# Scaled values of the token shift moved into the gated values' buffer, and four copy places for output and key groups

## The edit

In blocks 0 to 5 (`w < 6`) the scaled values of the token shift are written as float32 into `opb`, the buffer that holds the gated values of V until their transposes have left it, instead of into places 2 and 3 of `tmp`. All four places of `tmp` then serve O and F in turn (place `k % 4` instead of `k % 2`). The waits follow: a copy waits for the reader of four groups before instead of two, the first `mixk` waits until the transposes have read `opb`, and R's first two copies wait for all eight squares of F instead of for the last `mixr`. Blocks 6 and 7 stay as they were.

```diff
@@ -555,8 +555,14 @@
 
         return (0, 512) if w < 7 else ((0, 384) if part == 0 else (384, 512))
 
-    def tmix(hf):
-        return tb(2 + hf).rearrange("p (m c) -> p m c", m=4)
+    def tmix(w, hf):
+
+        t = opb[:, hf * 1024:(hf + 1) * 1024].bitcast(F32) if w < 6 else tb(2 + hf)
+        return t.rearrange("p (m c) -> p m c", m=4)
+
+    def ob(w, k):
+
+        return tb(k % 4) if w < 6 else tb(k % 2)
 
     def mu3(o, hf):
         return cols[:, o + 4 * hf:o + 4 * hf + 4].unsqueeze(2).to_broadcast([128, 4, 128])
@@ -861,21 +867,25 @@
                     k = 2 * c + b
                     if k < 2 and a == 7:
                         e.wait_ge(s_fin, 56)
+                    elif k < 4 and a < 6:
+                        e.wait_ge(s_vp, 8 * a + k + 5)
                     elif k < 2:
                         e.wait_ge(s_vp, 8 * (a + 1))
                     else:
-                        e.wait_ge(s_oa, 8 * a + k - 1)
+                        e.wait_ge(s_oa, 8 * a + k - (3 if a < 6 else 1))
                     e.wait_ge(s_grp, g + 1)
-                    e.activation(tb(k % 2), pacc[g % 2][:, :], AF.Copy).then_inc(BF[g % 2], 1)
+                    e.activation(ob(a, k), pacc[g % 2][:, :], AF.Copy).then_inc(BF[g % 2], 1)
                 elif what == "F":
                     k = 8 * c + b
-                    if k < 2:
+                    if k < 4 and a < 6:
+                        e.wait_ge(s_oa, 8 * a + k + 5)
+                    elif k < 2:
                         e.wait_ge(s_oa, 8 * (a + 1) if a < 7 else 62)
                     else:
-                        e.wait_ge(s_ka, 8 * a + k - 1)
+                        e.wait_ge(s_ka, 8 * a + k - (3 if a < 6 else 1))
                     e.wait_ge(s_grp, g + 1)
                     f0, f1 = f_cols(a, c)
-                    e.activation(tb(b % 2)[:, 0:f1 - f0], pacc[g % 2][:, 0:f1 - f0], AF.Relu,
+                    e.activation(ob(a, k)[:, 0:f1 - f0], pacc[g % 2][:, 0:f1 - f0], AF.Relu,
                                  scale=RT_HALF).then_inc(BF[g % 2], 1)
                 elif what == "G" and b == 0 and a < 7:
                     n = 4 * a + c
@@ -891,9 +901,9 @@
                         e.wait_ge(s_xr7, 4)
                     elif k >= 4:
                         e.wait_ge(s_fin, 8 * a + k - 3)
-                    elif k < 2:
-                        e.wait_ge(s_xr, 8 * (a + 1))
                     else:
+                        if k < 2 and a == 6:
+                            e.wait_ge(s_xr, 8 * (a + 1))
                         e.wait_ge(s_ka, 8 * (a + 1))
                     e.wait_ge(s_grp, g + 1)
                     e.activation(tr(k) if a < 7 else v7(k), pacc[g % 2][:, :], AF.Tanh, scale=0.5).then_inc(BF[g % 2], 1)
@@ -982,15 +992,18 @@
                 for hf in range(2):
                     k = 8 * w + 2 * lt + hf
                     e.wait_ge(s_d, k + 1)
+                    if lt == 0 and hf == 0 and w < 6:
+                        for c in range(4):
+                            e.wait_ge(s_opt[c], 32 * (w + 1))
                     if lt > 0 and w < 7:
                         e.wait_ge(s_xk, k - 1)
                     elif lt > 0:
                         e.wait_ge(s_xr, k - 1)
-                    e.tensor_tensor(tmix(hf), tile3(xrT, hf, lt), mu3(16, hf), op=OP.mult).then_inc(s_m, 1)
+                    e.tensor_tensor(tmix(w, hf), tile3(xrT, hf, lt), mu3(16, hf), op=OP.mult).then_inc(s_m, 1)
                 for hf in range(2):
                     k = 8 * w + 2 * lt + hf
                     e.wait_ge(s_m, 16 * w + (2 if w < 7 else 4) * lt + hf + 1)
-                    e.tensor_tensor(tile3(xkT, hf, lt), tmix(hf), h2(hf, lt, -1), op=OP.add).then_inc(s_xk, 1)
+                    e.tensor_tensor(tile3(xkT, hf, lt), tmix(w, hf), h2(hf, lt, -1), op=OP.add).then_inc(s_xk, 1)
             elif kind == "mixr" and (item[1] < 7 or item[2] < 2):
                 _, w, lt = item
                 for hf in range(2):
@@ -1001,10 +1014,10 @@
                         e.wait_ge(s_xr, k - 1)
                     else:
                         e.wait_ge(s_xk, 8 * w + 7 + hf)
-                    e.tensor_tensor(tmix(hf), tile3(xrT, hf, lt), mu3(24, hf), op=OP.mult).then_inc(s_m, 1)
+                    e.tensor_tensor(tmix(w, hf), tile3(xrT, hf, lt), mu3(24, hf), op=OP.mult).then_inc(s_m, 1)
                 for hf in range(2):
                     e.wait_ge(s_m, 16 * w + (8 + 2 * lt if w < 7 else 2 + 4 * lt) + hf + 1)
-                    e.tensor_tensor(tile3(xrT, hf, lt), tmix(hf), h2(hf, lt, -1), op=OP.add).then_inc(s_xr, 1)
+                    e.tensor_tensor(tile3(xrT, hf, lt), tmix(w, hf), h2(hf, lt, -1), op=OP.add).then_inc(s_xr, 1)
                 if lt == 3:
                     e.wait_ge(s_xr, 8 * (w + 1))
                     first = bass.AP(h2T, 15, [[8 * 528, 128], [528, 8]])
@@ -1020,6 +1033,8 @@
                     k = 4 * b + c
                     if k == 0:
                         e.wait_ge(s_al, 2 * a + 2)
+                        if a > 0:
+                            e.wait_ge(s_xr, 8 * a)
                     e.wait_ge(*ev(g))
                     n = 8 * a + k
                     if n >= 4:
@@ -1035,13 +1050,13 @@
                         e.wait_ge(s_x[x_cnt[("xload", a, c)][0]], 16 * x_cnt[("xload", a, c)][1])
                     e.wait_ge(*ev(g))
                     xh = xr_[c][:, b * 512:(b + 1) * 512]
-                    e.tensor_tensor(xh, tb((2 * c + b) % 2), xh, op=OP.add).then_inc(s_oa, 1)
+                    e.tensor_tensor(xh, ob(a, 2 * c + b), xh, op=OP.add).then_inc(s_oa, 1)
                 elif what == "F":
                     e.wait_ge(*ev(g))
                     if b == 0 and c == 0:
                         e.wait_ge(s_grp, gno[("O", a, 1, 3) if a < 7 else ("G", 6, 1, 3)] + 1)
                     f0, f1 = f_cols(a, c)
-                    t = tb(b % 2)[:, 0:f1 - f0]
+                    t = ob(a, 8 * c + b)[:, 0:f1 - f0]
                     e.tensor_tensor(optT[:, b * 512 + f0:b * 512 + f1], t, t, op=OP.mult).then_inc(s_ka, 1)
                 elif what == "G" and a < 7:
                     k = 4 * b + c
```

## The program it belongs to

```python
x_proj = (x @ w_in.T + b_in).reshape(b, l, h, -1)         # x: layernorm of the input, 16 x 2048 x 1024
q, k, v = jnp.split(x_proj, 3, axis=-1)                   # 16 heads of 64
att = jnp.einsum('blhd,bmhd->blmh', q, k) * scale
att = jax.nn.softmax(att, axis=2)
opt = jnp.einsum('blmh,blhd->blhd', att, v).reshape(b, l, d)   # att summed over m, times v
x = x + opt @ w_out.T + b_out
...
xr = mu_r * x + (1.0 - mu_r) * x_prev                     # x: layernorm, x_prev: one token earlier
xk = mu_k * x + (1.0 - mu_k) * x_prev
r = jax.nn.sigmoid(jnp.einsum('btc,dc->btd', xr, W_r))
k = jnp.einsum('btc,dc->btd', xk, W_k)
k_act = jnp.square(jax.nn.relu(k))
out = r * jnp.einsum('btc,dc->btd', k_act, W_v)           # added to x
```

## The kernel as it stood

| what | value |
|---|---|
| time, median of 3 runs | 1562.53 us (1560.11 to 1565.36) |
| profiled execution, slowest core: span | 1559.5 us (all cores 1550.6 to 1559.5) |
| the profiled execution's own time | not given apart from its span |
| ScalarE (ACT) busy | 1327.9 us, 85% |
| VectorE (DVE) busy | 1385.6 us, 89% |
| TensorE (PE) busy | 1319.6 us, 85% |
| GpSimd (POOL) busy | 753.3 us, 48% |
| mean granted TensorE clock by core | 0.955 to 0.960 of full speed |

### Its profile

How to read it: one execution, slowest core, us unless ns; L and a number is a source line. 1 busy time by engine, 2 the same in 40 slices (tenths; PEclk the granted TensorE clock), 3 DMA queues, 4 the chain that set the end, 5 groups by cost and what they waited for, 6 DMA issues and landing times.

```text
span 1559.5 us, 25960 instructions; the slowest of 8 cores (1550.6 to 1559.5 us)
## 1 busy us (share of the span) xinstructions
PE 1319.6 (85%) x6396; PEld 452.0 (29%) x6396; DVE 1385.6 (89%) x2338; ACT 1327.9 (85%) x1515; POOL 753.3 (48%) x840
## 2 busy tenths in 40 slices
PE   3676769889898899779998799888997899889858
PEld 2221223223232233223332233222332233223224
DVE  5699989899999899998988799998999899898974
ACT  4788989889899899889989799888998899888842
POOL 3211102596137751496134942496326941497582
PEclk9887889999999999999999999999999999999979
DMA  8998366686844354512763145512653135233632
GB/s 239 194 164 168 81 142 148 134 141 145 248 119 136 82 175 143 136 34 79 238 144 82 54 142 174 111 62 88 211 134 82 55 132 179 82 98 106 209 116 81
DMA packets 156116, 206.23 MB, mean 132 GB/s; under 512 B 123139, under 2 KB 123139, under 8 KB 143110
## 3 DMA queue, kind: packets, MB, share of 16 engines
q1 hardware_dynamic: 154438, 185.71, 40.3%
q0 software_dynamic: 1536, 18.88, 9.3%
HBM read 170.99 MB, written 37.76 MB: 134 GB/s over the span
## 4 chain that ended last, share of the span: by engine, by line
issue 33%; PE 26%; DVE 18%; POOL 13%; ACT 5%; DMA 4%; DVEq 1%; SPq 0%; POOLq 0%; ACTq 0%
PE pacc L662 19%; DVE srow L686 6%; DVE srow L682 6%; PE sg L593 5%; POOL x_r L1038 3%; ACT srow L805 2%; DVE st L704 2%; POOL xrT L981 2%; DMA wbuf<-wscr 2%; POOL xkT L993 2%; DVE st L705 2%; PE pacc L653 1%; POOL tmp L1004 1%; POOL optT L1045 1%; POOL rs_t L946 1%
## 5 line engine op out<-in xcount | busy, mean ns | idle before, releaser
L805 ACT ACTIVATE srow<-srow,nm 128x2048 f32<-128x2048 f32 x404 | 808.5, 2004 | 63.2 <-DVE srow L686 62.4
L686 DVE TENSOR_SCALAR_CACHE_REDUCE srow<-sg,nm 128x1024 f32<-128x1024 f32 x404 | 506.8, 1280 | 28.9 <-PE sg L593 25.8
L682 DVE TENSOR_SCALAR_CACHE_REDUCE srow<-sg 128x1024 f32<-128x1024 f32 x404 | 483.8, 1221 | 19.1 <-PE sg L593 13.5
L593 PE MATMUL sg<-kb,qb 64*128 64x512 bf16 x2048 | 320.2, 390 | 133.5 <-DVE srow L686 71.2
L805 ACT ACTIVATE x_ln<-x_ln,nm 128x2048 f32<-128x2048 f32 x108 | 216.9, 2008 | 43.8 <-DVE x_ln L686 43.8
L662 PE MATMUL pacc<-wbuf,optT 128*128 128x512 bf16 x928 | 220.9, 381 | 1.7
L662 PE MATMUL pacc<-hT,wbuf 128*128 128x512 bf16 x768 | 199.5, 406 | 8.4 <-DMA wbuf<-wscr 2.7
L1031 POOL TENSOR_TENSOR opb<-tmp,alpha 128x512 bf16<-128x512 f32 x56 | 58.2, 1044 | 277.1 <-DVE alpha L770 210.4
L662 PE MATMUL pacc<-xkT,wbuf 128*128 128x512 bf16 x544 | 139.0, 402 | 36.6 <-ACT tmp L878 26.8
L593 PEld LDWEIGHTS sg<-kb,qb 64*128 64x128 bf16 x2048 | 63.4, 94 | 365.2 <-issue 365.2
L682 DVE TENSOR_SCALAR_CACHE_REDUCE x_ln<-sg 128x1024 f32<-128x1024 f32 x108 | 132.0, 1222 | 30.4 <-PE sg L593 29.3
(11 more groups left out here) (94 smaller groups left out, 1479.6 us busy)
## 6 DMA issues: line engine op xcount, KB each, us to landing
wbuf<-wscr SPq DMA_DIRECT2D x91, 1024.0 KB, 5.7
x_r<-x_in SPq DMA_DIRECT2D x50, 512.0 KB, 7.9
out_tm<-x_r SPq DMA_DIRECT2D x64, 256.0 KB, 2.7
wscr<-wpk POOLq DMA_DIRECT2D x14, 1024.0 KB, 12.8
hscr<-kb SPq DMA_DIRECT2D x24, 256.0 KB, 8.0
x_ln<-x_in SPq DMA_DIRECT2D x8, 512.0 KB, 11.9
srow<-x_in SPq DMA_DIRECT2D x6, 512.0 KB, 18.3
srow<-wscr SPq DMA_DIRECT2D x3, 1024.0 KB, 5.3
```

Of the source, the lines that this page charges most:

```text
L593: mm = e.matmul(sg[(2 * n + ab) % 3][:, h * 512:(h + 1) * 512], qb[r0:r0 + 64, qo:qo + 128], kb[r0:r0 + 64, ko + h * 512:ko + (h + 1) * 51 ...
L682: e.tensor_scalar(s_rows(r, 0), src, 1.0, BIG, op0=OP.mult, op1=OP.min, accum_out=col).then_inc(s_row, 1)
L686: e.tensor_scalar(s_rows(r, 1), src, 1.0, nm[:, (r % 4) * 2:(r % 4) * 2 + 1], op0=OP.mult, op1=OP.min, accum_out=col).then_inc(s_row, 1)
L805: e.activation(s_full(r), s_full(r), AF.Exp, bias=nm[:, (r % 4) * 2 + 1:(r % 4) * 2 + 2], scale=-1.0, accum_out=zb[:, zc:zc + 1]).then_inc ...
```

## Measured

The kernel now needs 1.0% less time.

The changed kernel takes 1547.93 us (median), the kernel before in the same measurement 1565.13 us; ratio 0.9900, 95% interval 0.9883 to 0.9917, which is about 15.6 us of 1564 (13 to 18). The profiled executions are of nearly the measured length: spans of 1559.5 us before and 1546.1 us after on the slowest cores, 1555.2 and 1539.2 us as means of the eight cores. The granted clock is the same (0.955 to 0.960 before, 0.955 to 0.963 after), and so is ScalarE's busy time, 1327.9 and 1327.8 us: no work of ScalarE became shorter, its idle time went.

A forecast was written before the change was run, and what follows sets the result against it. The prediction took ScalarE's key copies, held up in fixed order by GpSimd's squares, as the limit in F. Estimates of 13, 17 and 20 us over six blocks led it to take 15 us: 1548 us, range 1540 to 1557.

The forecast's parts named there:

- a copy without a free place holds up everything behind it: F stage: ScalarE's copies, exponentials and TensorE's groups go in fixed order; block 2's copies waited 5.0 us for squares.
- 3.8 us of removable waits per block: F stage: waits of key copies for GpSimd's squares, 15.3 us in four stages, would go with four places.
- a new wait of R's first copy: End of F stage: R's first copy now needs the last square, leaving a new wait of 1.6 us.
- 2.2 us gained per block: F stage, blocks 0 to 5: 3.8 us of waits less 1.6 us of new wait, 13 us over six blocks.
- 3.4 us in block 2: Block 2's F stage: 5.0 us of waits go, 1.6 us is left; 20 us over six blocks by this alone.
- the prediction's five squares: GpSimd in block 2: five squares remain from 706.27 us at 1.01 us each, the last ending at about 711.4.
- The other estimate: GpSimd idled 2.8 us a block before squares; its last square can come no more than that earlier; 17 us overall.
- The way to slower: When R begins: GpSimd a 4.4 us xr tile further behind, R's first copy waits 6.0 us; 1576 us, chance of slower 0.05.
- Output groups: Output groups' copies: they showed no wait for places, so their further places give nothing.

## Review

### Why the prediction was right

**The cause.** The changed kernel is faster because ScalarE's copies of the key groups (F) no longer wait for GpSimd's squares: in four F stages these waits fell from 15.3 to 1.8 us. With two copy places, the third key copy needs the first square, and GpSimd makes the first squares only between the last tiles of the token shift. With the scaled values moved but the places left at two, the kernel took 1564.76 us (ratio 0.9998, 0.9986 to 1.0010); with four places for the key groups and two for the output groups it took 1544.91 us (0.9867, 0.9845 to 0.9890). The stretch between the first key copy and the first copy of the gate groups (R), over the six changed blocks, is 155.6 us before, 155.2 with the move alone, 134.8 with the whole change and 135.0 with key places only. So the gain is that of the key groups' places; the move only makes the room.

**Why a wait of a ScalarE copy costs the whole core.** The prediction said that a copy without a free place holds up everything behind it. The profile by stretches, 4 us each in the F stage of block 2, shows it in the kernel before (columns: PE, PEld, DVE, ACT, POOL busy, each with its count; then TensorE's clock, DMA share, GB/s):

```profile
696.00:700.00 4.00, 2.42 (x12) 0.82 (x12) 3.40 (x7) 2.21 (x3) 4.00 (x5) 1.00 0.72 262
700.00:704.00 4.00, 2.38 (x6) 0.87 (x7) 1.49 (x4) 3.12 (x5) 4.00 (x5) 0.62 0.00 0
```

and in the kernel after, the same part of the stage (7.5 us after its first key copy, 7.8 us before):

```profile
689.00:693.00 4.00, 4.00 (x22) 1.48 (x20) 4.00 (x9) 4.00 (x6) 4.00 (x5) 1.00 0.74 262
693.00:697.00 4.00, 4.00 (x23) 1.38 (x22) 4.00 (x7) 4.00 (x6) 4.00 (x5) 1.00 0.00 0
```

GpSimd is full in both. In the kernel before, the other three stand partly idle beside it: ScalarE waits for the square, TensorE for the bank that ScalarE would free, VectorE for the scores that TensorE has behind that group (1.49 us busy of 4). The Trainium skill, in "Trainium Architecture — The Big Picture", section "What this means for kernel authors", says that engines do not block one another unless a semaphore stands between them; the rows agree, as the chain of stops runs along the kernel's waits and its fixed order of work. With four places ScalarE, VectorE and TensorE are busy throughout these 8 us. What is left of the pause has moved to the end of the stage, where R's first copy waits:

```profile
701.00:705.00 4.00, 2.42 (x12) 0.82 (x12) 3.56 (x7) 2.59 (x4) 3.55 (x4) 1.00 0.29 121
```

**The terms.** The prediction counted 3.8 us of removable waits per block, kept 1.6 us of a new wait of R's first copy, and gave 2.2 us gained per block, with 3.4 us in block 2 worked out by itself. Block 2 gained 3.43 us (26.63 us from first key copy to R's first copy before, 23.20 after; the prediction's five squares of 1.01 us from 706.27 us end at 711.3 and not 711.4, which changes nothing). On the slowest core R's first copy waited 1.41 us in four of the six blocks, 1.69 in one and not at all in block 3, whose F and R groups are set two steps later. The mean of six blocks was 3.5 us (20.8 in all), so the per-block average of 2.2 was too small and block 2 the better guide. The mis-sized term is the 3.8 us: it held only the waits that the profile put down to a square. In blocks 1 and 4 the third wait, 1.5 us each, is put down to TensorE, though on other cores of the same execution the same wait is put down to a square; with four places it went as well. With these, the three waits come to 4.9 us per block; R's first copy took back 1.2 us and the last key copy, which the prediction did not name, 0.5 us (all as means of six blocks on the slowest core). That makes 3.2 us of the 3.4 us by which the stretch became shorter on these cores. The other estimate, by GpSimd's idle time of 2.8 us per block before squares, was right for what it bounds: counted from the first key copy, the last square ended 2.8 us earlier as the mean of the same four blocks and 2.9 us of all six. R's first copy gained half a us more than its last square, because before the change it came 0.69 us after that square's end (714.17 us in block 2, copy at 714.86) and now comes 0.15 us after it.

**From the stage to the whole.** The six stretches lost 20.8 us and the kernel about 15.6 us (13 to 18). In the profiled executions the mean of the eight cores fell by 16.0 us (1555.2 to 1539.2): the other parts of the six windows are 3.0 us longer, the stretch from R's first copy in block 6 to the first key copy of block 7 is 1.8 us longer (96.5 to 98.3 us), the time ahead of the first key copy 1.3 us longer, and block 6's own stretch and the end together 1.3 us shorter. Half of the difference of 4.8 us comes from the profiled execution of the kernel before, which was a quick one: ten other executions of that kernel, taken with the experiments, have means of 1555.6 to 1559.0 us over the eight cores, 1557.8 us together, and four of the changed kernel 1539.1 us together. By these the average core gained 18.7 us of the stage's 20.8; where the other 2 us went is open. The kernel with the move alone, which is as slow as the one before, also has the longer parts (903.3 and 97.7 us), so nothing shows that the change took these back. The time of the kernel is that of the slowest core, which was 5.2 us above the average core before and 7.4 us after; with four places for the key groups alone it was 4.6 us, so this too can be spread between executions, and its cause stays open. That the forecast of 1548 us met 1547.9 us so closely is in part luck: it took 15 us between estimates of 13 and 20, with the gain of the stage undersized and this difference between the slowest and the average core unforeseen.

**The way to slower.** The prediction named GpSimd being a tile behind when R begins, with a wait of 6.0 us for R's first copy. The wait exists and is a real cost, but at most 1.7 us long and mostly 1.4: in no block was GpSimd a tile of 4.4 us further behind. With R's copies started at place 0, so that the first needs the fifth square instead of the eighth, the wait was gone, and the kernel took 1535.52 us (ratio 0.9817, 0.9798 to 0.9836).

**Output groups.** The prediction expected nothing of their two further places, since no output copy had waited for one; the kernel without them was no slower.

### What to carry to other kernels

A copy place is held until its reader, on another engine, comes round to it; count places by how far that engine's order of work lets the reader fall behind, not by the length of the read: here a square of 1.04 us stood behind up to 4.4 us of token shift, and with two places the copies waited 15.3 us in four stages, with four 1.8 us. When places are handed from one stage to the next in rotation, let the next stage start with the place that comes free first: the same four places in another order were worth a further 9 to 12 us. To size such a change, take one stage of the timeline through with the new waits, rather than the sum of waits that carry the one label.

### What the runs showed of the hardware

TensorE's clock fell in the middle of a loaded stage. In the kernel before, a key group that had waited 2.82 us for its bank took 3.23 us for eight matmuls, against 1.89 us otherwise (timeline of block 2):

```profile
701.62 3.23 PE L662 MATMUL pacc<-xkT,wbuf 128*128 128x512 bf16 x8 [2.82 <-ACT tmp L878]
```

The granted clock of the stretch from 700 to 704 us is 0.62, a mean of time at 1.2 and at 2.4 GHz, and 0.95 or 1.00 around it. In the kernel after, a wait of 1.57 us in the same stage left the clock at 1.00 and the group at 1.89 us:

```profile
705.44 1.89 PE L668 MATMUL pacc<-wbuf,xrT 128*128 128x512 bf16 x8 [1.57 <-ACT tmp L909]
```

A wait of this length did not bring the clock down every time. On cores 2, 5 and 7 of the kernel before, the same group of block 2 had waited 2.81 us and still took 1.89 us, with the clock at 1.00 (timeline of core 2):

```profile
692.37 1.89 PE L662 MATMUL pacc<-xkT,wbuf 128*128 128x512 bf16 x8 [2.81 <-ACT tmp L878]
```

On the other five cores it took 2.90 to 3.57 us. The slower matmuls did not visibly lengthen the stage: from first key copy to R's first copy, block 2 took 26.60 to 26.63 us on the three cores without them and 25.49 to 27.04 us on the five with them (26.63 us on the slowest core), with the same three waits of ScalarE's copies for squares, of 0.83, 2.66 and 1.53 us within 0.02 us. So no part of the 20.8 us can be put down to the clock from these rows. Over all groups of this kind the mean matmul on the slowest core was 402 ns before, 386 ns after and 391 ns with the move alone, which has the waits of the kernel before.
